# Row groups of four pairs throughout, and the fold as two 64-row matmuls per head pair

### What is the reference?

```python
h = patches(x) @ W.T + b                              # 64 images, 64 tokens, 768 -> 256
q, k, v = split(LN(h) @ W_qkv.T)                      # 16 heads of 64
dots = q @ k.T / 16                                   # per image and head
dots = where(dots >= sixth_largest(dots), dots, -max)
h = h + (softmax(dots) @ relu(v)) @ W_out.T + b_out
x = LN(h)                                             # scanned over the 64 images, batch = tokens
for t in range(64):
    f, i = sigmoid(x[t] @ wf.T + c @ uf.T + bf), sigmoid(x[t] @ wi.T + c @ ui.T + bi)
    c = f * c + i * tanh(x[t] @ wc.T + c @ uc.T + bc)
h = h + tanh(x @ wo.T + c @ uo.T + bo)
```

### Which lines change?

Queries and folds get a table of groups (still eight of four pairs). `qd` loses its zero half. A fold step is now `(k, first head pair, number of head pairs)`: two steps for each group instead of four, each of 8 head pairs x 3 products x 2 heads, and every matmul has 64 rows of the array (one head's) and 64 columns; the even and the odd head write to different banks, so a fold step fills both `p_wide` banks. A query step of four head pairs now fills a bank by itself and is evicted on all 128 partitions. The row groups 4,4,8,4,4,4,2,2 become 4,4,4,4,4,4,4,2,2, one more projection, layer norm and turn of own rows. The orders of all engines and of the loads are written anew (left out here).

```diff
-QP = 4
-QROWS = QP * 2 * OWN
-ROW_GROUPS = (4, 4, 8, 4, 4, 4, 2, 2)
+Q_GROUPS = (4,) * 8
+Q_FIRST = tuple(sum(Q_GROUPS[:q]) for q in range(len(Q_GROUPS)))
+Q_ROWS = tuple(2 * OWN * n for n in Q_GROUPS)
+QROWS = max(Q_ROWS)
+FOLDS = tuple([(k, j, 512 // n) for k in range(2) for j in range(0, 8, 512 // n)] for n in Q_ROWS)
+ROW_GROUPS = (4, 4, 4, 4, 4, 4, 4, 2, 2)
...
+def query_group(pair):
+    return max(q for q in range(len(Q_GROUPS)) if Q_FIRST[q] <= pair)
+def folds_through(q, c, u):
+    return sum(2 * len(FOLDS[n]) for n in range(q)) + 2 * c + u + 1
...
-FILLS = [step if step[0] == "fold" else step[:2] for step in SCHEDULE["pe"]
-         if not (step[0] in ("query", "project") and step[2] > 0)]
+FILLS = [fill for step in SCHEDULE["pe"] for fill in (
+    [(*step, 0), (*step, 1)] if step[0] == "fold" else [step] if step[0] == "query" else
+    [] if step[0] == "project" and step[2] > 0 else [step[:2]])]
...
-        qd = halves("qd", [P, HP, 2, QROWS])
-        qk = halves("qk", [P, 2, KD, 2 * QP, P])
+        qd = halves("qd", [P, HP, QROWS])
+        qk = halves("qk", [P, 2, KD, 2 * max(Q_GROUPS), P])
...
             def query(q, n):
+                s, rows = Q_FIRST[q] % ZB, Q_ROWS[q]
                 if n == 0:
-                    pe.wait_ge(turn_lo, (QP * q + QP - 1) // 2 + 1)
+                    pe.wait_ge(turn_lo, (Q_FIRST[q] + Q_GROUPS[q]) // 2)
                     if q == 0:
                         pe.wait_ge(w_lo, weight_count("q1"))
-                    take("query", q)
-                s = QP * q % ZB
-                for j in range(HP // QUERIES * n, HP // QUERIES * (n + 1)):
+                take("query", q, n)
+                for j in range(HP // QUERIES):
                     for k in range(KD):
-                        last = mm3(wide(("query", q))[:, j * QROWS:(j + 1) * QROWS],
-                                   part(qw, lambda t: t[:, k, j * P:(j + 1) * P]),
-                                   part(zt, lambda t: t[:, k, s:s + QP, :].rearrange(
+                        last = mm3(wide(("query", q, n))[:, j * rows:(j + 1) * rows],
+                                   part(qw, lambda t: t[:, k, (HP // QUERIES * n + j) * P:(HP // QUERIES * n + j + 1) * P]),
+                                   part(zt, lambda t: t[:, k, s:s + Q_GROUPS[q], :].rearrange(
                                        "p s (i t) -> p (s i) t", t=TOKENS)[:, :, 0:OWN]), k == 0, k == KD - 1)
-                if n == QUERIES - 1:
-                    last.then_inc(query_done, 1)
+                last.then_inc(query_done, 1)
 
             def fold(q, c):
-
-                pe.wait_ge(query_lo, q + 1)
+                k, first, pairs = FOLDS[q][c]
+                rows = Q_ROWS[q]
+                pe.wait_ge(query_lo, QUERIES * (q + 1))
                 if q == 0:
                     pe.wait_ge(w_lo, weight_count("k1"))
-                take("fold", q, c)
-                k, j0 = c // 2, HP // 2 * (c % 2)
-                for j in range(HP // 2):
-                    last = mm3(wide(("fold", q, c))[:, j * P:(j + 1) * P],
-                               part(kw, lambda t: t[:, j0 + j, k * P:(k + 1) * P]),
-                               part(qd, lambda t: t[:, j0 + j, :, :].rearrange("p h r -> p (h r)")), True, True)
-                last.then_inc(fold_done, 1)
+                for u in range(2):
+                    take("fold", q, c, u)
+                for j in range(pairs):
+                    for n, (w, m) in enumerate(((0, 0), (0, 1), (1, 0))):
+                        for u in range(2):
+                            head = slice(HD * u, HD * u + HD)
+                            last = pe.matmul(wide(("fold", q, c, u))[:, j * rows:(j + 1) * rows],
+                                             kw[w][head, first + j, k * P:(k + 1) * P], qd[m][head, first + j, 0:rows],
+                                             start=n == 0, stop=n == 2)
+                            if n == 2 and j == pairs - 1:
+                                last.then_inc(fold_done, 1)
 
             def score(p):
-                q, image0 = p // QP, 2 * (p % QP)
-                pe.wait_ge(fold_lo, 2 * KD * (q + 1))
+                q = query_group(p)
+                image0 = 2 * (p - Q_FIRST[q])
+                pe.wait_ge(fold_lo, folds_through(q, len(FOLDS[q]) - 1, 1))
                 pe.wait_ge(turn_lo, p // 2 + 1)
...
-        def folded(q, c):
-            return wide(("fold", q, c))[:, :].rearrange("p (h i t) -> p h i t", h=HEADS // 2, t=OWN)
-        def fold_place(t, q, c):
-            at = c % 2 * P // 2
-            return t[:, q % 2, c // 2, :, at:at + P // 2].rearrange("p i (h t) -> p h i t", t=OWN)
+        def folded(q, c, u):
+            return wide(("fold", q, c, u))[:, :].rearrange("p (j i t) -> p j i t", i=2 * Q_GROUPS[q], t=OWN)
+        def fold_place(t, q, c, u):
+            k, first, pairs = FOLDS[q][c]
+            return t[:, q % 2, k, 0:2 * Q_GROUPS[q], :].rearrange("p i (j u t) -> p j u i t", u=2, t=OWN)[:, first:first + pairs, u, :, :]
+        def queried(q, n):
+            return wide(("query", q, n))[:, 0:HP // QUERIES * Q_ROWS[q]].rearrange("p (j t) -> p j t", t=Q_ROWS[q])
+        def query_place(t, q, n):
+            return t[:, HP // QUERIES * n:HP // QUERIES * (n + 1), 0:Q_ROWS[q]]
...
-            def query(q):
-                act.wait_ge(query_done, q + 1)
-                for u in range(2):
-                    r = slice(64 * u, 64 * u + 64)
-                    last = act.activation(qd[0][r, :, u, :], wide(("query", q))[r, :].rearrange("p (j t) -> p j t", j=HP),
-                                          ACT.Copy, scale=1 / SW)
-                last.then_inc(query_hi, 1)
-
-            def fold(q, c):
-                act.wait_ge(fold_done, 2 * KD * q + c + 1)
-                act.activation(fold_place(qk[0], q, c), folded(q, c), ACT.Copy).then_inc(fold_hi, 1)
+            def query(q, n):
+                act.wait_ge(query_done, QUERIES * q + n + 1)
+                act.activation(query_place(qd[0], q, n), queried(q, n), ACT.Copy, scale=1 / SW).then_inc(query_hi, 1)
+
+            def fold(q, c, u):
+                act.wait_ge(fold_done, folds_through(q, c, u))
+                act.activation(fold_place(qk[0], q, c, u), folded(q, c, u), ACT.Copy).then_inc(fold_hi, 1)
...
-            def query(q):
-                dve.wait_ge(query_hi, q + 1)
-                for u in range(2):
-                    r = slice(64 * u, 64 * u + 64)
-                    last = lo(qd[1][r, :, u, :], wide(("query", q))[r, :].rearrange("p (j t) -> p j t", j=HP), 1 / SW,
-                              qd[0][r, :, u, :])
-                last.then_inc(query_lo, 1)
-
-            def fold(q, c):
-                dve.wait_ge(fold_hi, 2 * KD * q + c + 1)
-                dve.tensor_tensor(fold_place(qk[1], q, c), folded(q, c), fold_place(qk[0], q, c), ALU.subtract
+            def query(q, n):
+                dve.wait_ge(query_hi, QUERIES * q + n + 1)
+                lo(query_place(qd[1], q, n), queried(q, n), 1 / SW, query_place(qd[0], q, n)).then_inc(query_lo, 1)
+
+            def fold(q, c, u):
+                dve.wait_ge(fold_hi, folds_through(q, c, u))
+                dve.tensor_tensor(fold_place(qk[1], q, c, u), folded(q, c, u), fold_place(qk[0], q, c, u), ALU.subtract
                                   ).then_inc(fold_lo, 1)
...
-            for t in (*qd, *pd):
+            for t in pd:
```

More of the change, by code:

```diff
@@ L70 @@
 WEIGHTS = ("tok0", "tok1", "v0", "v1", "q0", "q1", "k0", "k1", "out0", "out1", "ffn0", "ffn1", "rec0", "rec1")
-LOADS = ("x0 tok0 tok1 x1 x2 x3 tokb x4 v0 v1 own0 own1 q0 own2 x5 q1 small k0 k1 x6 x7 out0 out1 own3 own4 ffn0 x8 "
[3 rows of a table removed]
+LOADS = ("x0 tok0 tok1 x1 tokb x2 v0 x3 x4 v1 q0 x5 q1 own0 k0 own1 own2 x6 k1 out0 own3 x7 small out1 x8 x9 x10 ffn0 "
[3 rows of a table added]
 def group_of(pair):
     return max(r for r in range(NR) if FIRST_OF[r] <= pair)
+def query_group(pair):
+    return max(q for q in range(len(Q_GROUPS)) if Q_FIRST[q] <= pair)
+def folds_through(q, c, u):
+    return sum(2 * len(FOLDS[n]) for n in range(q)) + 2 * c + u + 1
 def gates_of(pair):
@@ L428, in read_out @@
             return {"turn": (turn_lo, n + 1), "turn_own": (own_lo, n + 1), "turnp": (pt_lo, n + 1),
-                    "score": (raw_ok, n + 1), "attend": (att_read, n + 1), "query": (query_lo, n + 1),
-                    "fold": (fold_lo, KD * 2 * n + step[-1] + 1 if kind == "fold" else 0),
+                    "score": (raw_ok, n + 1), "attend": (att_read, n + 1), "query": (query_lo, QUERIES * n + step[-1] + 1),
+                    "fold": (fold_lo, folds_through(*step[1:]) if kind == "fold" else 0),
                     "project": (project_read, n + 1), "lay": (laid_read, n + 1), "outx": (outx_read, n + 1)}[kind]
```

### Where does the old version spend its time?

One profiled execution on the slowest core, in us unless ns is written; L12 is line 12 of the kernel. 1 busy time (PEld: TensorE's weight loads), 2 busy tenths in 40 slices (PEclk: granted clock), 3 DMA queues, 4 the chain that ended last, 5 costly groups with the idle time before them and its releaser, 6 DMA issues.

```text
span 353.4 us, 15984 instructions; the slowest of 8 cores (350.1 to 353.4 us)
## 1 busy us (share of the span) xinstructions
PE 315.1 (89%) x5596; PEld 247.5 (70%) x5596; DVE 260.6 (74%) x916; ACT 207.4 (59%) x520; POOL 146.2 (41%) x346
## 2 busy tenths in 40 slices
PE   0878978799999999999999999999989999999661
PEld 0654755478978667568979776777966877788650
DVE  6367889977688987847598988777598696856324
ACT  3557798668867866656556775655347654451101
POOL 3744636968396422444446443343135102212002
PEclk9989999989999999999999999999999999999555
DMA  7989836444232000121111100000000000000001
GB/s 177 270 181 293 197 72 176 116 126 103 89 96 72 28 5 2 35 62 50 48 50 49 52 5 6 3 5 6 5 7 5 5 3 3 5 4 4 3 2 62
DMA packets 8594, 21.88 MB, mean 62 GB/s; under 512 B 1474, under 2 KB 2626, under 8 KB 8516
## 3 DMA queue, kind: packets, MB, share of 16 engines
q1 hardware_dynamic: 8516, 20.86, 21.6%
HBM read 19.80 MB, written 0.52 MB: 58 GB/s over the span
## 4 chain that ended last, share of the span: by engine, by line
PE 69%; DVE 11%; issue 9%; POOL 4%; ACT 3%; DMA 2%; DVEq 1%; POOLq 0%; SPq 0%; ACTq 0%
PE p_gates L740 7%; PE p_v L563 6%; PE p_v L565 5%; PE p_v L564 5%; PE p_gates L757 5%; PE p_wide L563 4%; PE p_wide L565 4%; PE p_wide L564 4%; PE p_embed L563 4%; PE p_embed L565 4%; PE p_embed L564 4%; PE p_attn L563 3%; DMA xf<-in_x 2%; PE p_attn L565 2%; PE p_attn L564 2%
## 5 line engine op out<-in xcount | busy, mean ns | idle before, releaser
L493 POOL TENSOR_TENSOR xs_lo<-xf,xs_hi 128x256 f16<-128x256 f32 x96 | 64.0, 690 | 32.2 <-ACT xs_hi L813 32.1
L563 PE MATMUL p_embed<-tokw_hi,xs_hi 128*128 128x256 f16 x168 | 47.7, 284 | 10.0 <-POOL xs_lo L493 9.9
L830 ACT ACTIVATE vn_hi<-p_v 128x512 f16<-128x512 f32 x64 | 38.1, 595 | 24.5 <-PE p_v L565 23.8
L919 DVE SCALAR_TENSOR_TENSOR vn_lo<-p_v,vn_hi 128x512 f16<-128x512 f32 x64 | 43.4, 685 | 9.3 <-ACT vn_hi L830 8.5
L563 PE MATMUL p_v<-vw_hi,zt_hi 128*128 128x512 f16 x128 | 48.7, 380 | 0.9 <-DVE vn_lo L919 0.9
L564 PE MATMUL p_v<-vw_lo,zt_hi 128*128 128x512 f16 x128 | 48.6, 380 | 0.0
L565 PE MATMUL p_v<-vw_hi,zt_lo 128*128 128x512 f16 x128 | 48.5, 379 | 0.0
L565 PE MATMUL p_embed<-tokw_hi,xs_lo 128*128 128x256 f16 x168 | 47.7, 284 | 0.0
L564 PE MATMUL p_embed<-tokw_lo,xs_hi 128*128 128x256 f16 x168 | 47.6, 284 | 0.0
L740 PEld LDWEIGHTS p_gates<-state_halves,recw_lo 128*128 128x128 f16 x768 | 32.1, 97 | 13.5 <-issue 9.7
L740 PE MATMUL p_gates<-state_halves,recw_lo 128*128 128x8 f16 x768 | 34.4, 167 | 7.5 <-DVE state_halves L1080 7.2
(11 more groups left out here) (158 smaller groups left out, 1096.6 us busy)
## 6 DMA issues: line engine op xcount, KB each, us to landing
xf<-in_x SPq DMA_DIRECT2D x32, 384.0 KB, 3.9
stage<-in_v_w SPq DMA_DIRECT2D x2, 512.0 KB, 7.6
hown<-h SPq DMA_DIRECT2D x64, 8.0 KB
stage<-in_q_w SPq DMA_DIRECT2D x2, 512.0 KB, 6.2
stage<-in_k_w SPq DMA_DIRECT2D x2, 512.0 KB, 9.0
stage<-in_out_w SPq DMA_DIRECT2D x2, 512.0 KB, 12.4
stage<-in_ffn_w SPq DMA_DIRECT2D x2, 512.0 KB, 8.7
stage<-in_rec_w SPq DMA_DIRECT2D x2, 512.0 KB, 7.2
```

What stands on the lines that cost most here:

```text
L493: pool.tensor_tensor(xs[1][:, p % XS, cut], xf[:, p % XB, cut], xs[0][:, p % XS, cut], ALU.subtract).then_inc(x_lo, 1)
L563: pe.matmul(o, sh, mh, start=start, stop=False, skip_group_check=skip)
L830: act.activation(vn[0][:, p % VB, 512 * hf:512 * hf + 512], p_v[hf][:, :], ACT.Relu).then_inc(v_hi[hf], 1)
L919: return dve.scalar_tensor_tensor(out=o, in0=src, scalar=scale, in1=hi, op0=op, op1=ALU.subtract)
```

### What were the times without the change?

| | us |
|---|---|
| median of 3 runs | 355.61 |
| lowest and highest | 354.34 and 355.70 |
| the profiled execution, device time | 354.94 |
| its span on the slowest core | 353.4 |
| TensorE busy, share of the span | 315.1, 89% |
| VectorE busy | 260.6, 74% |
| ScalarE busy | 207.4, 59% |
| GpSimd busy | 146.2, 41% |
| of the chain that ended last, TensorE | 69% |

### Faster or slower?

The kernel needs nearly the same time, 0.35% more.

| | before | after |
|---|---|---|
| median, 11 and 12 undisturbed runs, us | 354.8 | 356.1 |
| ratio of the times | | 1.0035, 95% interval 1.0022 to 1.0048 |
| span of the profiled execution, slowest core | 353.4 | 354.3 |
| mean granted TensorE clock, by core | 0.952 to 0.964 | 0.931 to 0.938 |
| TensorE busy | 315.1 | 311.1 |

A change forecast to save 7 us cost 1.3 us. In some runs two or more cores have a lower granted clock and take 10 us or more longer; the medians leave such runs out, and in the last two experiments, where every run of the kernel before was one, the undisturbed cores of both kernels are compared.

The account below looks back on a forecast made before the run. The prediction took TensorE to bound the kernel where the change acts. From 355.6 us it took 10.4 us for the fold and added back 3 us, giving 348.2; it predicted 348.5 us, range 342.5 to 357.

Parts of the forecast that it names:

- TensorE bounds the kernel: Where the change acts: TensorE busy 38.49 of 40 us from 240 to 280 us, so fold time counts nearly in full.
- A pair of half-height matmuls: Fold: the array's halves run side by side, a pair about 29 ns; 21.5 us become 11.1, 10.4 us less.
- The rival: Fold: the 26 ns floor holds for each small matmul, 22.3 us in all, 0.8 more than before; slower had chance 0.18.
- An allowance of 3 us: Fold: 3 us (2 to 4) taken back for the small-matmul floor and waits while both wide banks are evicted.
- The split of the group of eight: Row groups: eight pairs split, costing TensorE nothing in columns; one more layer-norm round on ScalarE and VectorE, hidden.
- the query evictions: ScalarE: 16 evictions of 591 ns lose their second half and become 16 shorter ones, off the path.
- The tail keeps its steps: End of the kernel, the last 34 us of serial recurrence: steps unchanged, no term in the sum.
- The sum: Whole kernel: 355.6 - 10.4 + 3 = 348.2 us.
- The way to the other side: Fold: 26 ns floor on separate halves, 0.8 us more, and with bank waits 358 us; slower had chance 0.18.

Follow-up runs that it names:

- the last two experiments: New fold in the old order with each group's second fold step later, 360.25 us; kernel before with its bias-row preparation cut into nine pieces, 352.87 us.

### Why was the prediction wrong?

The main cause of the outcome: the new fold did save TensorE 10 us of matmuls, less 3 us for its borders, and the newly written order that came with it lost 8.4 us in the first 80 us of the kernel and about 2 in the tail, so that nothing was left. With the order put on the old fold alone the kernel took 367.7 us; with the fold and the order together 356.1; with two places of that order repaired 350.3, against 355.0 for the kernel before.

- *TensorE bounds the kernel, so its time counts nearly in full.* Held in the new order between 80 and 315 us, where the loss rose by 1.5 us, less than the borders cost. There the old fold made the kernel 11.6 us slower than the new one, of which 3.7 are waits for the old query evictions. It did not hold in the old order, where the new fold gained nothing (363.0 us).
- *A pair of half-height matmuls costs what one matmul of 64 columns costs, 29 ns, so 10.4 us are saved.* Held: 24 pairs start within 0.68 us, and the fold's matmuls fell from 21.5 to 11.4 us. The rival, that the floor of small matmuls holds for each of the pair (22.3 us in all), is refuted: the two start 3 to 4 ns apart.
- *An allowance of 3 us for the floor and for waits for the banks.* The size was right by luck: 3.1 us go into 16 changes to half height and back, which the prediction did not have, some 96 ns each way. The waits for the fold's evictions are 0.2 us in this order; in the old order they were 6.6 us.
- *The split of the group of eight is nearly free, the query evictions don't matter.* TensorE's work as a whole fell by 9.9 us, which leaves the split next to nothing; what it costs by its place in the order no run shows. The query evictions fell from 9.5 to 6.0 us of ScalarE. The old ones were waited for only where the old fold ran in the new order.
- *The tail keeps its steps.* It has the same steps but gets more of them: 49 of the 64 recurrence steps have begun at the last value matmul, before it was 51, and from there on TensorE loses 21.2 us instead of 18.8. The term, put at nothing, was about 2 us. No run repaired this place.
- *The sum: time before, less the fold's gain, plus the allowance.* This is the step that failed. It took the rest of the kernel as unchanged, although all orders and the order of loads had been written anew. There the start lost 32.1 us of the first 80 instead of 23.7. Two places carry most of it. One block of VectorE, 7.9 us for the first state and the bias rows, stood ahead of the eviction of embedding 8: TensorE waited 3.8 us, and its clock was at half speed for 7 to 10 us. Spread in nine pieces, it gave back 3.5 to 4 us (352.2 us), where the same cut in the kernel before gave 0.5 to 1.9. And ScalarE waited 2.9 us for value weights with the splits of two patches behind them, and TensorE stood idle for 1.4 to 4.6 us around 21 us; with the weights behind the splits and the loads in their old order the kernel gained 1.6 to 1.9 us more (350.3 us), of which 0.7 lie in the first 80 us. That is 2 us above the forecast sum of 348.2.
- *The way to the other side was a fold without gain.* The kernel did end slower, by 0.35%, but not on that way. That 356.1 us lies inside the range of 342.5 to 357 is luck: its upper part stood for a fold without gain. A second rival was missing: that the schedule, and not the arithmetic, is what the diff changes most.

That the new fold needs another order is shown by the fold alone in the old one: 363.0 us. Fold steps there wait 6.6 us for both banks, and 16 us more are lost between 80 and 315 us. With its second steps moved later and the bank waits at 2.3 us, the median core was still 5 us slower than before, so most of that loss lies elsewhere and stays open. Open too are about 3 us more lost at the start than before, even with both repairs, and the 2 us of the tail.

### What carries over to other kernels?

When a diff rewrites the order of work, compare the orders first and price the places where a long step of one in-order engine, or a wait for a load, stands ahead of something that the busiest engine needs soon; a gain in the arithmetic says nothing of them. Putting two matmuls of 64 rows side by side is worth it where each stretch of them is long: the two borders cost 0.2 us against the 0.6 us that a step of 24 pairs saves here. And a step that takes two accumulation banks at once needs other work around it while they are read out: in the old order it waited 6.6 us for that, in the new one 0.2.

### What did the runs show of the hardware that was not expected?

- Two matmuls of 64 rows and 64 columns with different weights, on the two halves of the array and in two banks, share one 29 ns slot, although single matmuls of 8 columns don't come closer than 25 ns.
- A change from full to half height costs 76 to 97 ns, the way back about 96, at full clock.
- With an idle time of 3.8 us, short against the span, TensorE's clock went to 1.2 GHz for 7 to 10 us in every core; with 0.44 us in its place, and 1.9 us a little later, there was none.
- The low halves of the bias rows are operations on a single partition, and four of them still take VectorE 2.92 us, 0.67 us for the one of 512 columns; the eviction of 128 partitions x 512 columns behind them takes 0.68.
